# A vision tower's expert layer: 256-row tiles with W1 copied to fixed places by ScalarE, tokens gathered by table, results added into the output by scatter

## The chip, the cores and the metric

One core of one Trainium2 chip runs the whole program as one launch. Five engines work side by side: PE (TensorE, matmuls), DVE (VectorE), ACT (ScalarE), POOL (GpSimd) and SP (SyncE, which only issues DMAs). Each runs its own list of instructions in order, and they wait for one another by semaphores. The metric is the time of one execution on the device in microseconds.

## The reference

The input is 16 images of 3 x 64 x 64. Three stages follow, and each adds to a residual `h` of 16 x 256 tokens x 192 columns:

```python
h = tokens(x)                              # three patch levels, interpolated, fused
h = h + attention(layernorm(h))            # random-feature attention, 12 heads
h = h + ffn(layernorm(h))
# ffn:
v = clip(x @ v_w + v_b, -3, 3)
G = bk_green_diag((-2.0 + v) - 1j)         # two recurrences d = a - 1/c, along 256 tokens, both ways
feats = clip([G.real, G.imag], -10, 10)
probs = softmax(x @ gate_w + gate_b)       # 8 experts; the best two, weights normalised
hidden = gelu(x @ w1[e] + b1[e])           # 192 -> 768
y = hidden @ w2[e] + b2[e]                 # 768 -> 192
ffn = sum_over_best_two(comb * y) + bk_scale * (feats @ out_w + out_b)
```

The expert products are made in float32r with each operand split in a high and a low part: high x high, high x low and low x high are summed in PSUM.

## The kernel before

The program is a row of blocks, one after another, with a barrier between: tokens, attention, experts, output.

**Tokens** (to about 94 us) makes `h` and stores it in `h_dram`.

**Attention** goes over 16 images in a software pipeline: in step i it starts image i, finishes the attention of i-1, does the second layer norm of i-2, and chooses the experts of an image still earlier. For every token it chooses two experts, counts its place among the rows of each, and POOL scatters the normed row, its destination and its gate as 258 floats into `xs_dram` (L456: four indirect DMAs an image). DVE first copies the rows into that form (`keep_rows`, L887 and L888), after the scatter of the image before has landed. Beside it, W1 rows 0 to 127 and all of W2 are loaded image by image and split into high and low parts, by ACT (casts) and POOL (subtractions).

**Experts.** At its start a matmul sums the counts, DVE builds a table (which expert has tile n, and at which row it begins: `ex_i`, `row_i`, L1240 to L1259), SP loads the rest of W1 (rows 128 to 191), ACT and DVE split it, and SP writes padding rows behind each expert's rows, since a tile of 128 rows may reach past them. Then a loop runs over 71 tiles, 128 rows of one expert each. `emit(i)` on PE is: the first layer of tile i (L1134 to L1138, twice five matmuls, 384 columns each: the tile's rows stand still, the weights move), the transposes of tile i+1 (L1120, L1121), the second layer of tile i-1 (L1151 and L1152, six pairs, and the bias, L1153), and six transposes of the gelu's result of tile i (L1161). ACT does one gelu over 768 columns (L1205), the casts to the high parts (L1197, L1219, L1220) and a scaled half of y (L1214). DVE does the low parts (L1287, L1288, L1321, L1325), the sum y (L1317), and in 64 of the tiles four steps of the recurrence (L1299 to L1304). SP loads rows of the next tile; POOL copies the tags and scatters y into `y_dram` (L1085), each token's two rows to places of their own. After the loop DVE makes the green function (L1340 to L1352).

**Output** reads for each image the residual, both y rows of each token and the green function, makes the spectrum's product on PE (L1417), adds the four (L1405, L1431, L1435) and stores the result.

The order in all of this is written by hand; no planner is used.

Of the kernel before, what the change touches and what calls it, by code (L numbers as in the profile page):

```python
# [21 lines left out]
ALU = mybir.AluOpType  # L22
# [3 lines left out]
P = 128  # L26
# [11 lines left out]
REGION = B * T + P  # L38
NSLOT = NE * REGION + P
XW = D + EMB  # L40
ROW = XW + 2
NTILE = 2 * B * T // P + NE - 1
# [26 lines left out]
def tokens_block(nc, a, ident, h_dram):  # L69
# [3 lines left out]
    with ExitStack() as ctx:  # L73
# [20 lines left out]
        hs = sb("hs", [P, B, TJ, D])  # L94
        bank = [ctx.enter_context(nc.psum_tensor(f"tk{i}", [P, 512], F32)) for i in range(8)]
# [6 lines left out]
        h_out = sem("h_out")  # L102
        block = ctx.enter_context(nc.Block())
# [15 lines left out]
        def _(sp):  # L119
# [6 lines left out]
            sp.dma_start(fine[EMB:P], a["up1"].unsqueeze(1).broadcast_to([EMB, B, T])).then_inc(up1_in, 16)  # L126
            for b in range(0, B, 4):
                wait_out(sp, ("h", 8 + b // 2), ("h", 8 + b // 2 + 1))
                sp.dma_start(h_dram[:, b:b + 4], hs[:, b:b + 4].rearrange("p b j d -> p b (j d)")).then_inc(h_out, 16)
            sp.wait_ge(h_out, 16 * (B // 4))  # L130

        @block.gpsimd
        def _(pool):
# [3 lines left out]
                                    pattern=[[-1, P]], channel_multiplier=1).then_inc(const_ready, 1)  # L137
            pool.wait_ge(idx_in, 16)
# [7 lines left out]
            pool.wait_ge(const_ready, 2)  # L146
            nc.gpsimd.memset(top[EMB:P], 0.0).then_inc(zeros_ready, 1)
# [101 lines left out]
        def _(dve):  # L249
            copy_out(dve, 0, lambda o, i: dve.tensor_copy(o, i),  # L250
# [8 lines left out]
def expert_weights(nc, ctx):  # L259
    w = {n: ctx.enter_context(nc.sbuf_tensor("x_" + n, [P, UNITS, UF], F32R)) for n in ("w1h", "w1l")}  # L260
# [4 lines left out]
def attention_block(nc, a, keep, h_dram, h2_dram, xs_dram):  # L265

    ident, count, pot = keep["ident"], keep["count"], keep["pot"]
    w1h, w1l, w2s = (keep[n] for n in ("w1h", "w1l", "w2s"))
    with ExitStack() as ctx:
        sb = lambda n, s, d=F32: ctx.enter_context(nc.sbuf_tensor("a_" + n, s, d))  # L270
        raw_a, raw_c = sb("raw_a", [P, UF]), sb("raw_c", [P, UT, D])
# [11 lines left out]
        wqk_t = sb("wqk_t", [KH, 4, D + 1])  # L283
# [20 lines left out]
        masked = [sb(f"masked{i}", [P, GH, P]) for i in range(2)]  # L304
# [3 lines left out]
        h2 = sb("h2", [P, 2, TJ, D])  # L308
        stats2, mv2, rstd2 = sb("stats2", [P, TJ, 6]), sb("mv2", [P, TJ, 2]), sb("rstd2", [P, TJ])
        xn2 = sb("xn2", [P, TJ, D])  # L310
# [11 lines left out]
        dest = sb("dest", [P, TJ, 2])  # L322
        rows = sb("rows", [P, TJ, 2, ROW])
# [8 lines left out]
            chosen_ready slots_ready prefix_done rows_ready scattered h2_stored dve_step  # L332
            w_done gated tail rows_x rstd1_ready rstd2_ready gate_step count_step place_step norm_step att_step raw_in high low""".split()
        s = {n: sem("b_" + n) for n in names}
        block = ctx.enter_context(nc.Block())
        NSETUP = 15
# [16 lines left out]
        def _(sp):  # L353
            loads = [(omega[h * NF:(h + 1) * NF, h, 0:NF], a["omega_t"]) for h in range(6)]
            loads += [(wqk_t[:], a["wqk_t"]), (wqkv[:, :, 2 * H * HW:], a["wv"]), (w_out[:], a["w_out"]),
# [9 lines left out]
            def emit(i, one, two, tail, choice):  # L365
                if one:
                    if not (isinstance(i, int) and i == 0):
                        wait_apart(sp, s["low"], 2 * i)
                    cut = lambda t: t[:, bass.ds(i, 1)].rearrange("k u f -> k (u f)")
                    sp.dma_start(raw_a[:], cut(a["ew1"][0:P])).then_inc(s["raw_in"], 16)  # L370
                    sp.dma_start(raw_c[:], a["ew2"][:, bass.ds(i, 1)].rearrange("k u f d -> k (u f) d")
                                 ).then_inc(s["raw_in"], 16)
                if one and not (isinstance(i, int) and i == B - 1):
                    if not isinstance(i, int) or i >= 3:
                        sp.wait_ge(s["h2_ready"], i - 2)
                    sp.wait_ge(s["h_in"], 16 * (i + 1))
# [12 lines left out]
        def _(pool):
# [11 lines left out]
            g.iota(dest[:], [[2 * P, TJ], [1, 2]], base=0, channel_multiplier=2,  # L401
# [1118 lines left out]
```

## Time and profile before

| | us |
|---|---|
| median of 3 runs (lowest, highest) | 1025.65 (1022.37, 1028.29) |
| the profiled execution | 1025.63 |
| its span, first to last instruction | 1023.8 |
| attention, by its first and last POOL work | 94 to 568 |
| experts: setup, loop, end | 576 to 612, to 958, to 969 |
| output | 969 to 1024 |

Over the whole span PE is busy 79%, DVE 61%, ACT 35% and POOL 35%. These are means over stages with different limits, so a stage is read for itself: its windows, and in them the instructions in order of time. In a timeline the busy time of a PE matmul is longer than its distance from the next, because matmuls are pipelined; the distance of two starts is what one costs.

### The profile page before, as it was taken

Reading aid. Unit: us, or ns where it says so; the run is one execution under the profiler, and the core shown is the slowest. Engines: PE = TensorE matmul, PEld = TensorE weight load, DVE = VectorE, ACT = ScalarE, POOL = GpSimd, SP = SyncE. Lnnn points to the kernel's source line nnn. Section 1 sums busy time; section 2 is a strip of 40 time slices with the busy share of each in tenths; the row PEclk is TensorE's granted clock in tenths of the full one; section 3 lists DMA queues with packets and bytes.
Section 4 is the critical chain, followed back from the end, with each engine's and each line's share of the span. In section 5 each row is a group of like instructions: output and inputs, shape, how many; then the busy total and the mean of one; then the engine's idle time right before and its main releaser. Section 6 shows DMA issues by size and latency. Waiting matters only on the chain. (4 is left out here: it accounts for less than half of the span.)

```text
span 1023.8 us, 21957 instructions
## 1 busy us (share of the span) xinstructions
PE 806.8 (79%) x4612; PEld 678.9 (66%) x4613; DVE 620.9 (61%) x2662; ACT 358.2 (35%) x709; POOL 356.1 (35%) x694
## 2 busy tenths in 40 slices
PE   4644479989999999999982019999999999999355
PEld 3233257777776767676761019999999999999333
DVE  1022145677777777777655336888888888885333
ACT  1011134444343434343410244544444454454100
POOL 7713212233333333333323202434434434333233
PEclk9567579899898989898975558999999999999755
DMA  6103201111111111111001341111111111111087
GB/s 134 20 6 137 71 29 36 36 57 55 55 55 55 55 55 55 55 55 48 29 29 49 95 114 37 49 50 46 49 50 45 49 50 45 49 50 45 27 262 222
DMA packets 45659, 64.27 MB, mean 63 GB/s; under 512 B 8299, under 2 KB 38437, under 8 KB 45637
## 3 DMA queue, kind: packets, MB, share of 16 engines
q1 hardware_dynamic: 33013, 42.89, 14.4%
q0 software_dynamic: 8208, 17.92, 5.5%
q10 hardware_dynamic: 4416, 3.21, 0.9%
q8 instruction: 10, 0.16, 0.1%
q14 instruction: 12, 0.10, 0.0%
HBM read 37.81 MB, written 26.11 MB: 62 GB/s over the span
## 5 line engine op out<-in xcount | busy, mean ns | idle before, releaser
L1151 PE MATMUL e_yp<-x_w2s,e_hh 128*128 x426 | 133.0, 374 | 8.3 <-issue 3.1
L456 POOL DMA_INDIRECT xs_dram<-a_rows,a_slot x64 | 63.6, 993 | 205.2 <-DVE a_dest L913 190.6
L495 PE MATMUL a_s<-a_qb_t,a_kf_t 128*128 128x512 f32 x192 | 109.6, 700 | 0.9 <-ACT a_kf_t L659 0.9
L1152 PE MATMUL e_yp<-x_w2s,e_hl 128*128 x426 | 106.8, 251 | 0.0
L507 PEld LDWEIGHTS a_ab<-a_values,a_masked 128*128 128x128 f32 x768 | 97.1, 195 | 6.4 <-issue 5.6
L507 PE MATMUL a_ab<-a_values,a_masked 128*128 (+1 forms) x768 | 96.4, 258 | 0.0
L1151 PEld LDWEIGHTS e_yp<-x_w2s,e_hh 128*128 128x128 f32 x426 | 80.0, 188 | 23.3 <-issue 22.3
L743 DVE TENSOR_TENSOR a_masked<-a_s,a_causal 128x512 f32<-128x512 f32 x96 | 64.8, 689 | 31.8 <-PE a_s L495 23.7
L647 ACT ACTIVATE a_feat<-a_feat 128x384 f32<-128x384 f32 x32 | 16.7, 523 | 191.9 <-DVE a_feat L735 191.9
L654 ACT ACTIVATE a_qb_t<-a_r,a_eps_col 32x384 f32<-32x384 f32 x128 | 73.2, 572 | 29.2 <-PE a_r L529 27.9
L1085 POOL DMA_INDIRECT y_dram<-e_y,e_where x71 | 69.9, 985 | 37.2 <-issue 35.9
L1205 ACT ACTIVATE e_fbias<-e_hidden 128x768 f32<-128x768 f32 x71 | 57.6, 812 | 70.2 <-PE e_hidden L1138 69.3
L1152 PEld LDWEIGHTS e_yp<-x_w2s,e_hl 128*128 128x128 f32 x426 | 81.3, 191 | 0.0
L1214 ACT ACTIVATE e_fbias<-e_yp,e_slot_gate 128x192 f32<-128x192 f32 x71 | 29.9, 421 | 99.0 <-PE e_yp L1153 99.0
L495 PEld LDWEIGHTS a_s<-a_qb_t,a_kf_t 128*128 128x128 f32 x192 | 40.4, 229 | 31.5 <-issue 30.0
L1304 DVE SCALAR_TENSOR_TENSOR e_chain_state<-e_chain_state,e_size,e_next_a 48x2 f32<-48x2 f32 x256 | 54.9, 214 | 9.1
L1161 PE MATMUL e_ht<-ident,e_fbias 128*128 128x128 f32 x426 | 58.9, 275 | 0.5 <-ACT e_fbias L1205 0.5
L1321 DVE TENSOR_TENSOR e_hl<-e_ht,e_hh 128x512 fp32r<-128x512 f32 x71 | 49.1, 691 | 15.6 <-ACT e_hh L1219 14.5
L1134 PE MATMUL e_hidden<-x_w1h,e_xh 128*128 x142 | 55.2, 389 | 1.6 <-DVE e_xl L1288 1.6
L514 PE MATMUL a_r<-a_wqkv,a_xn_t 97*128 97x408 f32 (+1 forms) x128 | 53.8, 546 | 0.8 <-ACT a_xn_t L638 0.8
L1417 PE MATMUL o_spec<-o_w,o_gf 3*128 3x192 f32 x64 | 25.9, 561 | 35.2 <-DMA o_gf<-g_dram 35.2
L1138 PE MATMUL e_hidden<-e_w1x,e_xl 66*128 x142 | 49.1, 346 | 0.0
(250 smaller groups left out, 1861.2 us busy)
## 6 DMA issues: line engine op xcount, KB each, us to landing
e_x<-xs_dram SPq DMA_DIRECT2D x71, 129.0 KB, 2.1
o_rows<-y_dram SPq DMA_DIRECT2D x16, 384.0 KB
a_raw_c<-in_ew SPq DMA_DIRECT2D x16, 288.0 KB, 3.0
h_dram<-t_hs SPq DMA_DIRECT2D x4, 768.0 KB, 4.2
a_hb<-h_dram SPq DMA_DIRECT2D x16, 192.0 KB, 2.8
a_raw_a<-in_ew SPq DMA_DIRECT2D x16, 192.0 KB, 2.5
h_dram<-a_h SPq DMA_DIRECT2D x16, 192.0 KB, 1.9
e_raw_w<-in_ew SPq DMA_DIRECT2D x16, 192.0 KB, 3.5
```

The costliest lines, as they stand in the source:

```text
L456: pool.indirect_dma_start(out=xs_dram, in_=rows[:, j, k], in_offset=None, out_offset=bass.IndirectOffsetOnAxis(ap=slot[:, j, k:k + 1], axis=0)
L495: pe.matmul(S[j][:].rearrange("p h t -> p (h t)"), kf_t[:, g, j * P:(j + 1) * P], qb_t[:, g, j].rearrange("p h t -> p (h t)"), start=True, ...
L507: last = pe.matmul(AB[:, o + r * VW:o + (r + 1) * VW], masked[j][:, r], values[:, (i + 1) % 2, j, g * GH + r], start=j == 0, stop=True, sk ...
L654: last = act.activation(qb_t[own, :, j, r], q_t[own], ACT.Identity, bias=eps_col[own, 0:1])
L743: v.tensor_tensor(masked[n % 2][:], S[n % 2][:], causal[:].unsqueeze(1).broadcast_to([P, GH, P]), ALU.mult).then_inc(s["s_out"], 1)
L1085: pool.indirect_dma_start(out=y_dram, in_=y[:], in_offset=None, out_offset=bass.IndirectOffsetOnAxis(ap=where[:, 0:1], axis=0)).then_inc(s ...
L1134: pe.matmul(o, xh[:, 0], w(w1h), start=True, stop=False)
L1151: pe.matmul(Y[:, 0:2 * D], hh[:, f], w(f, 2 * D), start=f == 0, stop=False, skip_group_check=True)
L1152: pe.matmul(Y[:, 0:D], hl[:, f], w(f, D), start=False, stop=False, skip_group_check=True)
L1161: tr = pe.transpose(HT[:, f // 4, (f % 4) * P:(f % 4 + 1) * P], hid[:, f * P:(f + 1) * P], ident[:])
L1205: act.activation(hid[:].rearrange("p (n f) -> p n f", n=2), HID[:, :, 0:HALF], ACT.Gelu_apprx_tanh).then_inc(s["hid_ready"], 1)
L1304: g.scalar_tensor_tensor(out=after, in0=now, scalar=size[:, 0:1], in1=next_a[:, m], op0=ALU.mult, op1=ALU.add).then_inc(s["chain_step"], 1)
```

## The change

A tile now has 256 rows of one expert (`TW`), and there are 39 of them.

*Dispatch.* Attention scatters only a pair (token number, gate), 8 bytes, into a table `tbl_dram`, which the tokens block has filled with padding entries. The normed rows go, once for each token, to `x2_dram`, and the residual straight into the output. `keep_rows` is gone. W1 rows 128 to 191 (`w1s`) are split here too, image by image.

*The experts' loop.* SP loads a tile's entries, and POOL gathers the 256 rows from `x2_dram` by them (two indirect DMAs, four tiles ahead in program order). In the first layer the weights stand still and the tile's 256 rows move, so the hidden rows come out transposed, with b1 as the gelu's bias. The weights of a tile are copied by ACT to one of two fixed places (`w1`) by `stage`. The gelu writes float32; DVE casts it to the high part and subtracts for the low one. POOL scatters y into the output with an addition, one tile's after the other's has landed.

```diff
-            def keep_rows(i):
...
-                    v.tensor_copy(rows[:, :, k, 0:D], xn2[:]).then_inc(s["rows_x"], 1)
...
```

```diff
+            for i in range(NTILE):
+                if i + 4 < NTILE:
+                    gather(i + 4)
+                pool.wait_ge(s["y_ready"], 2 * (i + 1))
+                if i >= 1:
+                    pool.wait_ge(s["y_out"], 32 * i)
+                for j in range(2):
+                    pool.indirect_dma_start(out=out, in_=y[:, j], in_offset=None,
+                                            out_offset=bass.IndirectOffsetOnAxis(ap=tag[:, i % 8, j, 0:1].bitcast(U32), axis=0),
+                                            compute_op=ALU.add).then_inc(s["y_out"], 16)
```

```diff
+            def first(i, par):
+                pe.wait_ge(s["staged"], 3 * (i + 1))
+                pe.wait_ge(s["x_high"], i + 1)
+                pe.wait_ge(s["x_low"], 2 * i + 2)
+                if not (isinstance(i, int) and i == 0):
+                    pe.wait_ge(s["hid_ready"], FT * i)
+                for f in range(FT):
+                    if f >= 4:
+                        pe.wait_ge(s["hid_ready"], FT * i + f - 3)
+                    o = HID[:, f % 4, f // 4]
+                    w = lambda n, k=P: w1[0:k, par, n, f * P:(f + 1) * P]
+                    pe.matmul(o, w(0), xh[:, 0], start=True, stop=False)
+                    pe.matmul(o, w(1), xh[:, 0], start=False, stop=False)
+                    pe.matmul(o, w(0), xl[:], start=False, stop=False)
+                    pe.matmul(o, w(2), xh[:, 1], start=False, stop=False)
+                    pe.matmul(o, w(2, EMB), xl1[:], start=False, stop=True).then_inc(s["hid_done"], 1)
...
+                for f in range(FT):
+                    if f % 2 == 0:
+                        pe.wait_ge(s["hid_high"], 3 * i + f // 2 + 1)
+                        pe.wait_ge(s["hid_low"], 3 * i + f // 2 + 1)
+                    for j in range(2):
+                        c = slice(j * P, (j + 1) * P)
+                        pe.matmul(Y[:, j, 0:2 * D], hh[:, f, c], w(f, 2 * D), start=f == 0, stop=False, skip_group_check=True)
+                        last = pe.matmul(Y[:, j, 0:D], hl[:, f, c], w(f, D), start=False, stop=False, skip_group_check=True)
...
+            for i in range(SPEC0, NTILE):
+                first(i, i % 2)
+                if i + 1 < NTILE:
+                    turn(i + 1, 1 - i % 2, (i + 1) // 2)
+                second(i - 1)
+                if spec_image(i) < B:
+                    spectrum(spec_image(i))
```

```diff
+            def stage(i):
+                if i >= 2:
+                    act.wait_ge(s["hid_done"], FT * (i - 1))
+                e = act.value_load(ex_i[0:1, i:i + 1], min_val=0, max_val=NE - 1)
+                for n, w in enumerate((w1h, w1l, w1s)):
+                    act.copy(w1[:, i % 2, n], w[:, bass.ds(e, 1)].rearrange("p e f -> p (e f)").bitcast(F32)).then_inc(s["staged"], 1)
...
+            def emit(i, front, back_):
                 if front:
-                    act.wait_ge(s["hid_done"], i + 1)
+                    e = act.value_load(ex_i[0:1, bass.ds(i, 1)], min_val=0, max_val=NE - 1)
...
+                        act.wait_ge(s["hid_low"], 3 * i)
+                    for f in range(FT):
+                        act.wait_ge(s["hid_done"], FT * i + f + 1)
+                        act.activation(hid[:, f], HID[:, f % 4, f // 4], ACT.Gelu_apprx_tanh,
+                                       bias=b1[:, bass.ds(e, 1), f]).then_inc(s["hid_ready"], 1)
+                    if not (isinstance(i, int) and i == NTILE - 1):
                         high(i + 1)
                 if back_:
```

```diff
+                if i < NTILE:
+                    for f in range(0, FT, 2):
+                        dve.wait_ge(s["hid_ready"], FT * i + f + 2)
+                        if i:
+                            dve.wait_ge(s["y_half"], 3 * (i - 1) + f // 2 + 1)
+                        g.tensor_copy(hh[:, f:f + 2].rearrange("p f t -> p (f t)"), hid[:, f:f + 2].rearrange("p f t -> p (f t)")
+                                      ).then_inc(s["hid_high"], 1)
+                        dve.wait_ge(s["hid_high"], 3 * i + f // 2 + 1)
+                        g.tensor_tensor(hl[:, f:f + 2].rearrange("p f t -> p (f t)"), hid[:, f:f + 2].rearrange("p f t -> p (f t)"),
+                                        hh[:, f:f + 2].rearrange("p f t -> p (f t)").bitcast(F32), ALU.subtract).then_inc(s["hid_low"], 1)
+                        if f == 0 and i + 1 < NTILE:
```

*Spectrum.* The recurrence is now split in 16 segments that run side by side, in pieces of DVE work in tiles 0 to 18. From tile 22 on each tile's PE work ends with the spectrum of one image; ACT issues the loads of the green function and the stores into `spec_dram`. The output block is gone: after the loop POOL adds `spec_dram` into the output by eight DMAs.

```diff
+            pool.wait_ge(s["y_out"], 32 * NTILE)
+            for k in range(2):
+                pool.wait_ge(spec_out[k], 16 * (B // 2))
+            for k in range(0, 32, 4):
+                cut = slice(k * D, (k + 4) * D)
+                pool.dma_start(out_rows[:, cut], spec_rows[:, cut], accum_op=ALU.add).then_inc(s["added"], 16)
+            pool.wait_ge(s["added"], 16 * 8)
```

ACT in the loop before (one turn; `e_fbias` is the gelu's result and the scaled half of y, `e_hh` the hidden rows' high part):

```order
L1205 ACTIVATE e_fbias<-e_hidden 128x768 [waits f_hidT_done,f_hid_done]
L1194 REGISTER_ALU
L1197 CAST e_xh<-e_xt 128x256 [waits f_hid_done,f_x_turned]
L1213 REGISTER_ALU [waits f_gate_ready,f_y_done]
L1214 ACTIVATE e_fbias<-e_yp,e_slot_gate 128x192 [waits f_y_ready]
L1219 CAST e_hh<-e_ht 128x512 [waits f_y_done,f_hidT_done]
L1220 CAST e_hh<-e_ht 128x256
```

ACT in the loop after (from the cast of the next tile's rows to the last copy, after which the next gelus follow; `e_w` the fixed place of W1, `x_w1h`, `x_w1l` and `x_w1s` its parts):

```order
L1183 CAST e_xh<-e_xt 128x512 [waits f_x_turned]
L1211 ACTIVATE e_y<-e_yp,e_tag 128x192 [waits f_y_out,f_y_done]
L1211 ACTIVATE e_y<-e_yp,e_tag 128x192 [waits f_y_done]
L1188 TENSOR_LOAD e_ex_i [waits f_hid_done]
L1188 ISA x2
L1190 ISA
L1190 COPY e_w<-x_w1h 128x768
L1190 REGISTER_ALU
L1190 COPY e_w<-x_w1l 128x768
L1190 REGISTER_ALU
L1190 COPY e_w<-x_w1s 128x768
```

Between the scaled halves of y, which wait for the second layer, and the next gelu now stand three copies of 768 columns; the casts of the hidden rows are gone from this engine.

PE before, at the end of a tile's work (`e_hl` and `e_hh` are the low and high hidden rows, `e_ht` the transposed ones):

```order
L1152 MATMUL e_yp<-x_w2s,e_hl 128x192
L1153 ISA
L1153 MATMUL e_yp<-e_w1x,e_bias_rows 128x192
L1161 MATMUL e_ht<-ident,e_fbias 128x128 [waits f_hid_high,f_hid_low,f_hid_ready]
L1161 MATMUL e_ht<-ident,e_fbias 128x128 x5
```

PE after, the same place and the start of the next first layer:

```order
L1137 MATMUL e_yp<-x_w2s,e_hl 128x192
L1141 ISA
L1141 MATMUL e_yp<-e_shared,e_two_rows 128x192 x2
L1157 UNCONDITIONAL_BRANCH
L1157 ISA
L1111 ISA [waits f_x_high,f_staged]
L1113 REGISTER_ALU [waits f_x_low]
L1119 MATMUL e_hidden<-e_xh,e_w 128x256 [waits f_hid_ready]
L1120 MATMUL e_hidden<-e_xh,e_w 128x256
```

The transposes of the hidden rows are gone. The first layer now waits for the staged weights, and in it the fifth and sixth block wait for the gelu of this same tile's first two:

```order
L1119 MATMUL e_hidden<-e_xh,e_w 128x256
L1120 MATMUL e_hidden<-e_xh,e_w 128x256
L1121 MATMUL e_hidden<-e_xl,e_w 128x256
L1122 MATMUL e_hidden<-e_xh,e_w 128x256
L1123 MATMUL e_hidden<-e_xl,e_w 128x256
L1119 MATMUL e_hidden<-e_xh,e_w 128x256 [waits f_hid_ready]
L1120 MATMUL e_hidden<-e_xh,e_w 128x256
```

Before, the first layer of a tile had one wait for the tile before; now the wait stands in its midst.

## Rows read from the trace of the kernel before

**Rows 1.** Windows: us; busy of PE, PEld, DVE, ACT, POOL; PEclk, DMA, GB/s.
```profile
94.00:568.00 474.00, 394.27 (x2096) 306.25 (x2096) 297.46 (x1173) 159.67 (x306) 158.18 (x196) 0.82 0.15 49
568.00:612.00 44.00, 1.73 (x6) 1.07 (x7) 17.77 (x40) 16.82 (x22) 5.32 (x19) 0.50 0.44 109
612.00:958.00 346.00, 337.26 (x2195) 318.87 (x2196) 262.21 (x1376) 166.52 (x353) 131.23 (x408) 0.99 0.16 47
970.00:1024.00 54.00, 25.95 (x64) 18.17 (x64) 20.39 (x33) 0.00 (x0) 16.62 (x18) 0.50 0.75 234
```

**Rows 2.** Timeline of PE, loop: start us, us, engine, line, operation, out<-in, count.
```profile
762.53 0.34 PE L1135 MATMUL e_hidden<-x_w1l,e_xh 128*128 x1
762.71 0.34 PE L1136 MATMUL e_hidden<-x_w1h,e_xl 128*128 x1
...
764.12 0.27 PE L1120 MATMUL e_xt<-ident,e_x 128*128 128x128 f32 x1
764.23 0.27 PE L1121 MATMUL e_xt<-ident,e_x 128*128 128x128 f32 x1
764.51 0.43 PE L1151 MATMUL e_yp<-x_w2s,e_hh 128*128 x1
764.78 0.25 PE L1152 MATMUL e_yp<-x_w2s,e_hl 128*128 x1
764.87 0.36 PE L1151 MATMUL e_yp<-x_w2s,e_hh 128*128 x1
...
766.31 0.28 PE L1153 MATMUL e_yp<-e_w1x,e_bias_rows 66*128 x1
```

**Rows 3.** Timeline of DVE: attention's end, table, loop, chain's end [idle before <-releaser].
```profile
543.49 0.36 DVE L887 COPY a_rows<-a_xn 128x384 f32<-128x384 f32 x1 [1.91 <-DMA xs_dram<-a_rows,a_slot]
...
557.08 0.36 DVE L887 COPY a_rows<-a_xn 128x384 f32<-128x384 f32 x1 [4.90 <-DMA xs_dram<-a_rows,a_slot]
...
582.84 0.19 DVE L1259 CAST e_row_i<-e_row_f 1x72 int32<-1x72 f32 x1
...
763.17 0.69 DVE L1321 TENSOR_TENSOR e_hl<-e_ht,e_hh 128x512 fp32r<-128x512 f32 x1 [0.23 <-ACT e_hh L1219]
763.78 0.41 DVE L1325 TENSOR_TENSOR e_hl<-e_ht,e_hh 128x256 fp32r<-128x256 f32 x1
...
963.02 1.74 DVE L1348 RECIPROCAL e_raw_w<-e_raw_w 16x256 f32<-16x256 f32 x1
```

**Rows 4.** Timeline of POOL between attention and experts.
```profile
567.21 0.96 POOL L456 DMA_INDIRECT xs_dram<-a_rows,a_slot  x1 [0.30 <-issue]
575.71 0.10 POOL L1033 MEMSET e_zeros<- 128x1 f32 x1 [7.54 <-POOLq L269]
```

**Rows 5.** DMA issues of the loop: KB each, median us from issue to landing.
```profile
e_x<-xs_dram SPq DMA_DIRECT2D x69, 129.0 KB, 2.1
y_dram<-e_y,e_where POOLq DMA_INDIRECT x70, 2.3
```

**Rows 6.** Timeline of ACT in the setup of the experts.
```profile
578.71 0.30 ACTq L1177 DMA_DIRECT2D e_chains<-in_eb  x1
...
579.94 0.83 ACT L1184 CAST e_w1s<-e_raw_w 128x768 fp32r<-128x768 f32 x1
580.67 0.83 ACT L1185 CAST e_w1x<-e_raw_w 64x768 fp32r<-64x768 f32 x1
```

**Rows 7.** Groups by line, ACT, loop: count, busy us, mean ns, idle us <-releasers.
```profile
L1219 ACT CAST e_hh<-e_ht 128x512 fp32r<-128x512 f32 x71 | 41.6, 587 | 12.4 <-PE e_ht L1161 12.4
L1214 ACT ACTIVATE e_fbias<-e_yp,e_slot_gate 128x192 f32<-128x192 f32 x70 | 29.5, 421 | 95.4 <-PE e_yp L1153 95.4
L1220 ACT CAST e_hh<-e_ht 128x256 fp32r<-128x256 f32 x71 | 26.8, 377 | 0.0
```

**Rows 8.** Windows in attention, columns as in rows 1.
```profile
300.00:307.00 7.00, 5.90 (x52) 5.54 (x51) 6.05 (x30) 5.14 (x11) 0.00 (x0) 0.99 0.00 0
307.00:314.00 7.00, 6.42 (x16) 3.48 (x16) 4.43 (x20) 3.74 (x8) 4.80 (x6) 0.52 0.21 75
```

More of the change, by code:

```diff
@@ L768, in emit @@
                     mask(i, 3)
-                if choice:
-                    keep_rows(i - 1)
                 if tail:
@@ L1163, in _ @@
-            emit(0, True, False, False)
-            emit(1, True, True, False)
-            with pe.Fori(2, NTILE - 1) as i:
-                emit(i, True, True, False)
-            emit(NTILE - 1, True, True, True)
-            emit(NTILE, False, True, True)
+                for c in range(2):
+                    for j in range(2):
+                        last = pe.transpose(XT[:, c, j * P:(j + 1) * P], x[:, par, j, c * P:(c + 1) * P], ident[:])
+                last.then_inc(s["x_turned"], 1)
@@ new lines, in spectrum @@
+            def spectrum(b):
+                pe.wait_ge(g_in[b % 2], 16 * (b // 2 + 1))
+                if b >= 1:
+                    pe.wait_ge(s["spec_copied"], b)
+                for j in range(TJ):
+                    last = pe.matmul(SPEC[:, j * D:(j + 1) * D], gf[:, b % 2, j * P:(j + 1) * P], w_spec[:], start=True, stop=True)
+                last.then_inc(s["spec_done"], 1)
+            turn(0, 0, 0)
+            first(0, 0)
+            turn(1, 1, 0)
+            first(1, 1)
+            turn(2, 0, 1)
@@ new lines, in _ @@
+            second(0)
+            with pe.Fori(1, SPEC0 // 2) as m:
+                for par in range(2):
+                    first(2 * m + par, par)
+                    turn(2 * m + par + 1, 1 - par, m + par)
+                    second(2 * m + par - 1)
+            for i in range(SPEC0, NTILE):
[5 more added lines that the diff above has]
+                    spectrum(spec_image(i))
@@ L1221, in _ @@
-            emit(0, True, False, False)
-            emit(1, True, True, False)
-            with act.Fori(2, NTILE - 1) as i:
-                emit(i, True, True, False)
-            emit(NTILE - 1, True, True, True)
-            emit(NTILE, False, True, True)
+                    for j in range(2):
+                        act.wait_ge(s["y_done"], 2 * (i - 1) + j + 1)
+                        if j == 0 and i >= 2:
+                            act.wait_ge(s["y_out"], 32 * (i - 1))
+                        act.activation(y[:, j], Y[:, j, D:2 * D], ACT.Copy, scale=tag[:, (i - 1) % 8, j, 1:2]
+                                       ).then_inc(s["low_ready"], 1)
@@ new lines, in chain_ratio @@
+            def chain_ratio():
+                now, before = run[:, 1:], run[:, 0:SL]
+                by_c = lambda t: t.rearrange("p c k s -> p k s c")
+                chain(g.tensor_tensor(by_c(prod), before, before, ALU.mult))
+                chain(g.tensor_tensor(inverse, prod[:, 0], prod[:, 1], ALU.add))
+                chain(g.reciprocal(inverse, inverse))
+                chain(g.tensor_tensor(by_c(prod), now, before, ALU.mult))
+                chain(g.tensor_tensor(ratio[:, 0], prod[:, 0], prod[:, 1], ALU.add))
+                chain(g.tensor_tensor(by_c(prod), now, before[:, :, :, ::-1], ALU.mult))
+                chain(g.tensor_tensor(ratio[:, 1], prod[:, 1], prod[:, 0], ALU.subtract))
+                chain(g.tensor_tensor(ratio, ratio, inverse.unsqueeze(1).broadcast_to([LANES, 2, SL, SEG]), ALU.mult))
```

789 lines of the change are left out of this document (329 added, 460 removed).

## The prediction

> **What bounds the kernel now.** I read the table of windows by stage first [rows 1]; in it look at PE's busy time against the length of each stretch. Attention (94 to 568 us) has PE busy 394 of 474 us; the 44 us from 568 to 612 have it busy 1.7 us; the loop over 71 expert tiles (612 to 958) is full, 337 of 346 us at a granted clock of 0.99; and the last 54 us run at 0.75 of the DMA engines with PE at half clock. So the loop pays for every PE instruction, and the two stretches around it pay for latency and bytes. A tile takes 346 / 71 = 4.87 us. Then PE in order of time inside one tile [rows 2]: a 384-column matmul starts 0.18 us after the one before (762.53, 762.71), a 192-column one holds PE 0.09 us (764.78 to 764.87), five pairs of both take 1.44 us (764.87 to 766.31), so 0.288 a pair, and a transpose takes 0.11. The gap from the last transpose to L1151, 764.23 to 764.51, is 0.28 us, 0.17 of it the load of the expert's number.
>
> **The change part by part.** The sum is made in the profiled execution, whose span of 1023.8 us lies 1.8 us under its own time, 1025.63; that is the median of the runs (1025.65), so no correction follows.
>
> *Attention.* Removed are DVE's row copies (keep_rows) with their wait for the scatter of the image before. In the last images that wait was 1.91 and 4.90 us, and with its four copies (0.36 us for the wide one, so some 0.95 in all) the last two images lose over 7 us [rows 3]; I take 6.6 off, with 3 and 8 as ends. Added for each image are one ACT cast of 384 columns, one POOL subtraction, two loads and two more stores on SP; the scatter still issues 64 indirect DMAs of about 1.26 us with their gap [rows 4], now 8 bytes a row. ACT is busy 160 and POOL 158 of 474 us there [rows 1], and that idle time covers it; without the cover the cast costs 16 x 0.5 = 8 us. For the fills in the token stage I take nothing, plus or minus 2. The experts' first POOL instruction then comes at 575.71 - 6.6 = 569.1 [rows 4].
>
> *Setup.* Gone are the 16 casts and 8 subtractions of W1 and the nine stores of padding rows, on which the first load of rows waited. What stays is the table: row_i was written at 583.0, 7.3 us after the block's first instruction [rows 3, 4]. Behind it now stand the tag load (2.1 us to landing, as for the e_x loads, and 0.4 to issue), two indirect gathers (1.26, then 2.3 from issue to landing as the scatters have, [rows 5]), the turn, a cast and two subtractions (2.1), and what is left of three copies (2.2). That puts the first matmul at about 587 instead of 612. Two firsts and one second follow before the first y is done: some 15 us, plus 4 because PE begins at half clock [rows 1], so 606.
>
> *Loop.* 39 tiles of 256 rows replace 71 of 128. On PE a tile needs 30 matmuls of 256 columns, 4 transposes, 12 pairs and 2 bias matmuls. The 256-column price isn't in the trace; on the line through 0.09 us at 192 and 0.18 at 384 it is 0.12 (ends 0.11 and 0.135, which make 10 us over the loop). PE alone: 30 x 0.12 + 4 x 0.11 + 0.17 + 12 x 0.288 + 2 x 0.11 = 7.9 us. The six transposes of the hidden rows are gone, since the first layer now arrives transposed.
>
> But PE does not decide. ACT's own order after it is: two y, three copies of 128x768, six gelus, one cast. The y wait for the end of second(i-1), and the copies behind them do not depend on it but queue there. PE has only four free halves of PSUM in the next first, so its fifth and sixth block wait until ACT comes back to the gelu. The ring, with ACT's starts 0.1 closer than its durations (579.94 and 580.67 are 0.73 apart at 0.83 each, [rows 6]): two y 2 x 0.33 (421 ns at 192 columns, [rows 7]); three copies 3 x 0.73 = 2.20; expert load 0.10; first gelu 0.47 (421 ns and 64 columns more at the 0.82 ns that lie between the 587 and 377 ns casts, [rows 7]); two blocks 10 x 0.12 = 1.20; turn 0.44; load 0.17; second 3.68; handovers 0.30. Sum 9.22 us, against 7.9 for PE alone: PE stands some 1.3 us in every tile. In the 17 tiles with spectrum work ACT also issues two DMAs ahead of its gelus, 0.3 each and a little between [rows 6]: 9.9 us.
>
> DVE's tile: three casts, three subtractions at 0.69, four smaller ones at 0.41: 5.1 us if the 512-column cast from SBUF goes like the copies of 384 columns in 0.36 [rows 3], 5.8 if it costs as much as a subtraction. Both fit in 9.2. The chain's two longest pieces hold a reciprocal of 1.74 us each (256 elements, [rows 3]) and some twelve operations of 0.41 to 0.69; they overrun the free time by 3 us in all. POOL issues four indirect DMAs, 5.0 us of 9.2. The scatter now adds into the output; the trace has only plain scatters, 2.3 us from issue to landing [rows 5]. The next scatter waits for this landing, which has 4 us to spare; an add that lands in 6 us more or less sets the period, 10.2. I take a landing of 2 to 3 us, since the rows are the same size, and keep 6 as the end.
>
> 38 further tiles: 21 x 9.22 + 17 x 9.9 = 362, less 5 (the last two stage nothing), plus 3 for the chain: 360. Last y done 606 + 360 = 966, 8 us after the old loop's end.
>
> *Tail.* Gone is the output block, 970 to 1023.8. Added: the last y, scatter and landing, 7 us, and then 3.1 MB of spectrum added from DRAM into the output by eight DMAs. No row shows such a DMA. The output block moved 234 GB/s [rows 1]: 3.1 MB counted once is 13 us; counted three times, as two reads and a write, 40. I take 20, nearer the first end, since the old block also waited between its transfers. By the Trainium skill ("DMA: Bandwidth & Descriptors", Anatomy of one DMA) a DMA from GpSimd costs a fixed 2.0 us and its bytes at 436 GB/s; an estimate by this page would be 9 us for the eight in a row and bring the end 11 us forward. No run here shows it for an adding DMA.
>
> End: 966 + 7 + 20 + 1 = 994, and 1.8 around the span: **996 us**.
>
> **The rivals.**
> 1. *PE is the bound after all.* If the copies ran before the y became ready, the ring would lose 2.2 us, and a tile would take 8.1 (8.5 late). That is 45 us less over the loop: 951. Against it: the copies stand behind the y in ACT's order, and ACT issues in order. Chance 0.10.
> 2. *The clock falls (slower than before).* In attention PE was granted 0.99 in one stretch, then 0.52 in the next while busy 6.4 of 7 us [rows 8], though the first was busy too, with small matmuls. The new loop leaves PE idle over a second in every tile, at the same place, which the old one did not. If the mean over the loop is 0.85, a tile takes 10.15 and 10.8, 36 us more in all: 1032. It decides from a period of about 10.0 in the middle (30 us over 38 tiles), so a mean clock near 0.87. Against it: between the gaps the matmuls are wide and dense, as in the loop that kept 0.99. The Trainium skill has a section for it ("TensorE: Matmul & The Clock Gate", A second HAM failure mode: psum-queue depth-cycling): short idles between groups of matmuls that cycle through PSUM banks made the clock swing. By that page this loop, which cycles four banks, would go this way; the trace agrees for attention but not for the old loop, which had no such gaps. Chance 0.13.
> 3. *The adding DMAs are slow.* Landing in 6 us makes the tiles 10.2 and 10.5 and the end 8 us later: 1037. For it: an add must read what it writes. Against: 128 rows of 768 bytes are little, and nothing else presses on the DMA engines in the loop (share 0.16). Chance 0.10, with the tail alone at 40 us (1016) inside my forecast's upper end.
> 4. *Several small overruns* (attention's cast uncovered 8, tail 40, handovers 0.1 longer a tile 4): 1020 to 1030, no change. Chance 0.07.
>
> **How the numbers follow.** The forecast holds 0.60, and its own range is 978 to 1016. Within 0.5% (5 us, about what can be told from no change) lies rival 4 and the rim of 2 and 3: 0.09. Slower: most of 2 and 3, 0.20. Faster: the forecast, rival 1 and what is left, 0.71. The range reaches into rival 1 and over 2 and 3's centres: 955 to 1038.
>
> **What would show it.** In the new profile: the first wide matmul near 587; tiles 9.2 us apart in the middle; PE's wait inside the first layer put down to ACT's gelu and about 1 us long; ACT's copies 0.83 us, directly behind the y; DVE waiting for PE, not the other way; the granted clock at 1.00 through the loop. A period at 8.1 with no PE wait for the gelu shows rival 1; a clock below 0.9 in the loop rival 2; ACT or POOL waiting for the result's scatter rival 3. A DVE that PE waits for, or an attention stretch that isn't some 7 us shorter, would break the sum in a place I counted as covered.

## The result, and the profile after

The changed kernel takes 1070.16 us (median of 10 runs, 1061.44 to 1077.96), the kernel before 1023.85 (10 runs, 1021.79 to 1030.38). Three runs of the changed kernel, 1076.85 and more, count as slow; the fast ones alone give a ratio of 1.0423, 95% interval 1.0384 to 1.0462. I had forecast 996, faster. The profiled execution took 1054.79 us (span 1053.1) at a mean granted clock of 0.86; the other runs had 0.83 to 0.85, so the profile shows the mildest of them.

The windows by stage, which answer to [rows 1], and below them four stretches of 5 us from the loop; columns as there:

```profile
94.00:568.00 474.00, 394.67 (x2096) 306.50 (x2096) 285.01 (x1109) 169.61 (x322) 174.09 (x213) 0.82 0.16 47
568.00:600.00 32.00, 12.99 (x41) 9.23 (x41) 7.95 (x23) 11.04 (x17) 10.32 (x18) 0.50 0.15 29
600.00:1000.00 400.00, 396.17 (x2244) 323.53 (x2244) 213.36 (x505) 227.71 (x440) 191.57 (x144) 0.97 0.29 49
1000.00:1053.00 53.00, 20.58 (x124) 17.37 (x122) 9.67 (x21) 6.69 (x16) 16.71 (x15) 0.73 0.48 81
800.00:805.00 5.00, 3.94 (x27) 3.48 (x26) 4.80 (x10) 1.91 (x5) 2.04 (x2) 1.00 0.42 73
805.00:810.00 5.00, 5.00 (x18) 3.63 (x18) 1.90 (x5) 2.66 (x6) 2.48 (x2) 0.61 0.15 15
810.00:815.00 5.00, 5.00 (x19) 4.10 (x19) 0.00 (x0) 1.87 (x4) 0.82 (x2) 0.50 0.30 30
815.00:820.00 5.00, 5.00 (x29) 4.47 (x28) 3.62 (x8) 1.07 (x3) 1.90 (x2) 0.87 0.20 52
```

In the loop PE is busy 396 of 400 us: it waits for next to nothing. I had forecast that it would stand 1.3 us in every tile. It now issues 2244 matmuls in 400 us, 5.6 a us, where the old loop issued 6.3 [rows 1], though its first layer had 384 columns a matmul and the new one has 256; so they cost more than I had them cost. In the last three stretches the clock falls to half with PE busy in every moment; a pause of 1.06 us, in which PE waited for VectorE, lies before them.

PE in order of time inside a first layer (start us, us, engine, line, operation, out<-in, rows*columns of the weights, moving operand, count):

```profile
761.98 0.39 PE L1119 MATMUL e_hidden<-e_xh,e_w 128*128 128x256 f32 x1
762.20 0.28 PE L1120 MATMUL e_hidden<-e_xh,e_w 128*128 128x256 f32 x1
762.32 0.28 PE L1121 MATMUL e_hidden<-e_xl,e_w 128*128 128x256 f32 x1
762.44 0.28 PE L1122 MATMUL e_hidden<-e_xh,e_w 128*128 128x256 f32 x1
762.64 0.38 PE L1123 MATMUL e_hidden<-e_xl,e_w 64*128 64x256 f32 x1
762.96 0.39 PE L1119 MATMUL e_hidden<-e_xh,e_w 128*128 128x256 f32 x1
...
770.68 0.25 PE L1137 MATMUL e_yp<-x_w2s,e_hl 128*128 x1
770.86 0.46 PE L1141 MATMUL e_yp<-e_shared,e_two_rows 64*128 x2
771.25 0.39 PE L1119 MATMUL e_hidden<-e_xh,e_w 128*128 128x256 f32 x1
```

Read the distances of the starts. L1120 to L1121 to L1122: 0.12 us each, the price I had put on all thirty. But into the matmul of 64 rows it is 0.20, out of it 0.32, and one further 0.22. The excess is 0.08 + 0.20 + 0.10 = 0.38 us a block, so a block takes 0.98 instead of 0.60. The two bias matmuls at the tile's end (L1141) have 64 rows too. The same fifth matmul of the old kernel, in PE's timeline of before, had 66 rows and no excess (0.18, 0.17):

```profile
762.89 0.34 PE L1137 MATMUL e_hidden<-e_w1s,e_xh 128*128 x1
763.07 0.34 PE L1138 MATMUL e_hidden<-e_w1x,e_xl 66*128 x1
763.24 0.34 PE L1134 MATMUL e_hidden<-x_w1h,e_xh 128*128 x1
```

ACT's timeline in the same tile, which answers to [rows 6, 7]:

```profile
761.00 0.73 ACT L1211 ACTIVATE e_y<-e_yp,e_tag 128x192 f32<-128x192 f32 x2 [3.10 <-PE e_yp L1141]
761.73 0.83 ACT L1190 CAST e_w<-x_w1h 128x768 fp32r x1
762.47 0.83 ACT L1190 CAST e_w<-x_w1l 128x768 fp32r x1
763.21 0.83 ACT L1190 CAST e_w<-x_w1s 128x768 fp32r x1
763.94 1.66 ACT L1202 ACTIVATE e_hid<-e_hidden,e_b 128x256 f32<-128x256 f32 x4
766.10 0.47 ACT L1202 ACTIVATE e_hid<-e_hidden,e_b 128x256 f32<-128x256 f32 x1 [0.51 <-PE e_hidden L1123]
...
771.25 0.73 ACT L1211 ACTIVATE e_y<-e_yp,e_tag 128x192 f32<-128x192 f32 x2 [3.10 <-PE e_yp L1141]
```

Copies and gelus have the prices I gave them, and ACT waits for PE: 3.10 us before the y, 0.51 before the last gelus. From y to y it is 10.25 us. The marks ahead of the loop and the tail (start us, us, and so on):

```profile
569.77 0.31 POOL L1042 MEMSET e_wide<- 128x256 f32 x1 [7.49 <-POOLq L283]
...
588.90 0.58 PE L1119 MATMUL e_hidden<-e_xh,e_w 128*128 128x256 f32 x1 [3.59 <-ACT e_w L1190]
...
1031.05 6.87 POOL L1085 DMA_DIRECT2D result<-spec_dram  x8 [2.20 <-DMA result<-e_y,e_tag]
```

The first two answer to [rows 4] and to my 569.1 and 587; the last begins the spectrum's eight adding DMAs, which take 22.0 us to the span's end.

I had put 4 us on PE's beginning at half clock. The clock stays at half from the first wide matmul (588.90) to about 615, through two whole first layers, though PE waits for only 1.65 us of that; it rises in the second layer that follows. A window of the changed kernel, and one of e1 (the first experiment below), where the clock has risen at 591.5, still inside the first of these layers:

```profile
607.00:614.00 7.00, 7.00 (x25) 5.66 (x25) 0.00 (x0) 2.27 (x5) 0.55 (x1) 0.50 0.00 0
```

```profile
592.00:600.00 8.00, 5.98 (x49) 5.57 (x48) 5.33 (x15) 6.53 (x13) 1.90 (x2) 1.00 0.12 33
```

### The profile page after: what moved, and what is told of

It reads as the page before. It is cut to its first block and busy times, and to the rows that moved or that the text cites. A ratio compares the mean times of both kernels' runs of the same rounds, so it can differ in the third digit from the quotient of the medians.

```text
span 1053.1 us, 17001 instructions
## 1 busy us (share of the span) xinstructions
PE 868.5 (82%) x4751; PEld 689.6 (65%) x4752; DVE 533.3 (51%) x1689; ACT 429.8 (41%) x821; POOL 436.3 (41%) x440
## 5 line engine op out<-in xcount | busy, mean ns | idle before, releaser
L1077 POOL DMA_INDIRECT result<-e_y,e_tag x78 | 125.4, 1608 | 145.0 <-DVE e_y L1403 133.1
L1393 DVE CAST e_hh<-e_hid 128x512 fp32r<-128x512 f32 x117 | 52.1, 445 | 192.9 <-PE e_yp L1137 181.0
L478 POOL DMA_INDIRECT tbl_dram<-a_entry,a_slot x64 | 63.5, 993 | 199.7 <-DVE a_token L926 162.1
L1202 ACT ACTIVATE e_hid<-e_hidden,e_b 128x256 f32<-128x256 f32 x234 | 104.3, 471 | 67.6 <-PE e_hidden L1123 66.1
L1065 POOL DMA_INDIRECT e_x<-x_dram,e_tag x78 | 81.8, 1049 | 100.6 <-PE e_xt L1105 81.9
L1119 PE MATMUL e_hidden<-e_xh,e_w 128*128 128x256 f32 x234 | 93.5, 400 | 7.4 <-ACT e_w L1190 5.2
L1123 PE MATMUL e_hidden<-e_xl,e_w 64*128 64x256 f32 x234 | 93.0, 398 | 0.0
L1396 DVE TENSOR_TENSOR e_hl<-e_hid,e_hh 128x512 fp32r<-128x512 f32 x117 | 81.1, 693 | 4.0
L1119 PEld LDWEIGHTS e_hidden<-e_xh,e_w 128*128 128x128 f32 x234 | 45.1, 193 | 40.8 <-issue 9.3
L1121 PE MATMUL e_hidden<-e_xl,e_w 128*128 128x256 f32 x234 | 67.4, 288 | 0.0
L1120 PE MATMUL e_hidden<-e_xh,e_w 128*128 128x256 f32 x234 | 67.4, 288 | 0.0
```

Of the source, the lines that this page charges most:

```text
L1065: pool.indirect_dma_start(out=x[:, i % 2, j], out_offset=None, in_=x2_dram, in_offset=bass.IndirectOffsetOnAxis(ap=tag[:, i % 8, j, 0:1].b ...
L1077: pool.indirect_dma_start(out=out, in_=y[:, j], in_offset=None, out_offset=bass.IndirectOffsetOnAxis(ap=tag[:, i % 8, j, 0:1].bitcast(U32) ...
L1119: pe.matmul(o, w(0), xh[:, 0], start=True, stop=False)
L1120: pe.matmul(o, w(1), xh[:, 0], start=False, stop=False)
L1121: pe.matmul(o, w(0), xl[:], start=False, stop=False)
L1123: pe.matmul(o, w(2, EMB), xl1[:], start=False, stop=True).then_inc(s["hid_done"], 1)
```

## The experiments

**e1_fifth_128.** The fifth matmul gets 128 rows; the lower half of its moving operand is zero.

```diff
-        xl1 = sb("xl1", [EMB, TW], F32R)
+        xl1 = sb("xl1", [P, TW], F32R)
...
+            g.memset(xl1[:].bitcast(F32), 0.0).then_inc(s["consts"], 1)
...
-                    pe.matmul(o, w(2, EMB), xl1[:], start=False, stop=True).then_inc(s["hid_done"], 1)
+                    pe.matmul(o, w(2), xl1[:], start=False, stop=True).then_inc(s["hid_done"], 1)
...
```

> The fifth matmul of each block of the first layer takes 128 rows instead of 64 (the lower half of its moving rows is zero, so the sum is the same); nothing else changes. Theory A (a matmul of 64 rows between matmuls of 128 rows costs about 0.38 us, because PE has to change over before and after it): a block of five starts 0.60 us after the one before instead of 0.98, PE alone would need about 8.0 us a tile, and then ACT's ring of the prediction decides: 9.2 to 9.5 us in the middle and about 10 late, span about 1013. Theory B (the rate of the 256-column matmuls is what was mispriced): blocks stay at 0.98, span stays near 1053. Theory C (the loss is the clock, the shapes don't matter): blocks 0.98 at full clock, and only the time at half clock could change.

Measured: 985.65 us (984.72 to 986.36), ratio to before 0.9628 (0.9582 to 0.9674). The profiled span falls from 1053.1 to 983.5. PE's timeline:

```profile
706.04 0.28 PE L1120 MATMUL e_hidden<-e_xh,e_w 128*128 128x256 f32 x1
...
706.51 0.28 PE L1124 MATMUL e_hidden<-e_xl,e_w 128*128 128x256 f32 x1
706.63 0.28 PE L1120 MATMUL e_hidden<-e_xh,e_w 128*128 128x256 f32 x1
...
708.80 0.39 PE L1120 MATMUL e_hidden<-e_xh,e_w 128*128 128x256 f32 x1 [0.84 <-ACT e_hid L1203]
```

Its loop as one window:

```profile
600.00:950.00 350.00, 326.97 (x2326) 304.62 (x2325) 217.94 (x510) 217.62 (x445) 194.13 (x146) 1.00 0.33 57
```

Blocks are 0.59 us apart, and now PE waits for ACT's gelu before its fifth block, as forecast. Tiles are 9.1 to 9.2 us apart (forecast 9.22). The span is 30 us under the 1013 that I expected: the first y comes 13 us earlier than in the changed kernel, and the late tiles, those with spectrum work, take 9.1 instead of 10. Adding 64 rows of zeros to each of 234 matmuls thus made the kernel 84 us faster in the medians.

**e5_fifth_96.** The same with 96 rows (`xl1` and `w(2, 96)`).

> As the first experiment, with 96 rows in the fifth matmul instead of 128 (rows 64 to 95 are zero). Theory A as a change-over at 64 rows or fewer: as with 128 rows, blocks 0.59 us, tiles 9.1 us, span about 984. Theory A as a change-over at any row count but 128: blocks stay at 0.98, tiles 10.25, span about 1053.

Measured in a single run: 989.5 us, tiles of 9.18. So 96 rows behave as 128 do, and the old kernel's 66 did too (there with 384 columns); the only sizes tried that cost the excess are 64 and, below, 3.

**e2_grouped.** 64 rows are kept, but the short matmuls of four blocks, then of two, are put behind their long ones: two excursions (going over to 64 rows and back) in a first layer instead of six.

```diff
-                for f in range(FT):
+                for group in (range(0, 4), range(4, FT)):
+                    for f in group:
...
+                    for f in group:
+                        pe.matmul(o(f), w(f, 2, EMB), xl1[:], start=False, stop=True, skip_group_check=True).then_inc(s["hid_done"], 1)
```

> The same matmuls with 64 rows, but put together: four blocks' matmuls of 128 rows, then their four of 64 rows, then the same for the last two blocks. So two changes to 64 rows and back in a tile instead of six. Theory A (the change-over costs): about 1.5 us less a tile on PE, 10.25 to 8.8, and with the later gelus perhaps 9.3 to 9.6; span 1015 to 1030. Theory A2 (64 rows are slow by themselves): period stays at 10.25 or rises since the gelu waits longer; span 1053 to 1060.

Measured: 1010.21 us (1003.75 to 1013.75), ratio 0.9879 (0.9825 to 0.9932), tiles of 9.40 in the middle. PE's timeline:

```profile
709.85 0.28 PE L1123 MATMUL e_hidden<-e_xh,e_w 128*128 128x256 f32 x1
710.05 0.74 PE L1125 MATMUL e_hidden<-e_xl,e_w 64*128 64x256 f32 x4
711.43 0.39 PE L1120 MATMUL e_hidden<-e_xh,e_w 128*128 128x256 f32 x1 [0.64 <-ACT e_hid L1204]
```

One takes 0.38 us (L1123 in the changed kernel) and four in a row 0.74, so they start (0.74 - 0.38) / 3 = 0.12 apart, like long ones. A matmul of 64 rows isn't slow; going over to it and back is. The Trainium skill ("TensorEngine Tiling (Array Packing)", Key Properties) says that a change of the tiling mode drains TensorE. No mode is asked for in this kernel, so that the change of rows is such a change is my reading, and no run shows a drain as such; the trace fits it, with 0.38 us for going and coming back.

**e3_128_early and e4_early_only.** ACT's three copies are put ahead of the y in its order, with 128 rows (e3, on top of e1) and with 64 (e4).

```diff
+                if i + 2 < NTILE:
+                    stage(i + 2)
                 if back_:
...
                 emit(i, i < NTILE, i > 0)
-                if i + 2 < NTILE:
-                    stage(i + 2)
```

> As the first, and ACT copies the weights of tile i+2 before it takes up y of tile i-1 instead of behind it. Theory A with the prediction's ring: the copies leave the ring, PE alone decides: 8.0 to 8.2 us in the middle, 8.9 to 9.1 late, span about 970. If ACT's order never mattered: the same as the first.

> ACT's copies before y, as in the third, with the fifth matmul left at 64 rows. Theory A: PE is the bound at 10.25 us a tile, so nothing changes, span 1050 to 1056. The prediction's ring as the bound: 1 to 2 us a tile less, span 980 to 1010.

Measured: e3 961.73 us (961.33 to 965.59), ratio 0.9406 (0.9358 to 0.9455); e4 1068.6 (1067.36 to 1070.99), 1.0438 (1.0385 to 1.049). Windows of e3, then of e4:

```profile
600.00:940.00 340.00, 321.58 (x2344) 305.75 (x2342) 220.46 (x517) 223.63 (x449) 210.45 (x153) 0.99 0.36 60
650.00:750.00 100.00, 96.60 (x709) 92.76 (x709) 80.69 (x195) 71.09 (x142) 69.45 (x48) 0.98 0.36 56
```

```profile
650.00:700.00 50.00, 50.00 (x297) 41.23 (x296) 28.81 (x80) 32.01 (x60) 26.60 (x20) 1.00 0.29 46
850.00:861.00 11.00, 11.00 (x40) 8.94 (x41) 1.08 (x4) 5.30 (x10) 4.73 (x4) 0.55 0.25 39
861.00:872.00 11.00, 11.00 (x64) 8.97 (x63) 4.52 (x10) 4.89 (x11) 4.00 (x4) 0.99 0.30 58
```

With 128 rows the tiles shrink to 8.0 us, PE busy 97%: ACT's ring had been the bound in e1. With 64 rows the same move does next to nothing (10.17 a tile), since PE is the bound there: by the rows of one matmul it is worth 24 us or none. And e4 shows what the mildest profile of the changed kernel may well have hidden (its other runs, at mean clocks like e4's 0.838, have no profile): five stretches of 10.2 us at half clock in the loop (one at 851.0 to 861.2, above). The first follows a pause of 1.2 us behind the recurrence's long piece. The other four lie in late tiles, with PE busy without a gap before and in them, and make a tile 15.5 us instead of 11.1. All five begin inside a first layer and end in the second layer behind it. They are why e4's span, 1067.9, lies above the 1050 to 1056 expected. In e1, e3 and e5 there are one or two short ones (e1: 0.57 from 763 to 766), behind the recurrence's pauses.

**e6_chain_spread.** On e3: the recurrence's two long pieces are cut into five and given to tiles of their own, the earlier steps moved up.

```diff
...
-                if 15 <= i <= 16:
-                    chain_run(i - 15)
-                if i == 17:
-                    chain_ratio()
-                if i == 18:
-                    chain_green()
+                if 12 <= i <= 13:
+                    chain_run(i - 12)
+                if 14 <= i <= 15:
+                    chain_ratio(i - 14)
+                if 16 <= i <= 18:
+                    chain_green(i - 16)
```

> As the third (128 rows, early copies), with the recurrence's work cut finer: three steps a tile in tiles 1 to 6, four carries in 8 to 11, and its two long pieces in two and three parts. Theory (the two long tiles, 12.3 and 10.3 us of 8.0, are DVE's long pieces, 6.6 us together, and the fall of the clock comes from the pause they make): both tiles come down to 8 to 8.5, no fall, 5 to 7 us less, span 953. If the two tiles stay long, their cause is where the unrolled part of PE's program begins, or ACT's wait for the green function.

Measured: 956.24 us (955.92 to 958.73), ratio 0.9328 (0.93 to 0.9357). The two tiles of 12.31 and 10.31 us in e3 (from y to y) become at most 8.6. Its loop as one window:

```profile
600.00:930.00 330.00, 323.32 (x2362) 307.15 (x2360) 223.33 (x523) 225.24 (x452) 206.22 (x148) 1.00 0.37 62
```

The clock stays at 1.00 with PE busy 323 of 330 us (119.6 of 120 from 800 to 920), so a full PE alone doesn't bring the falls of e4.

**e8_spec_64.** On e6: the spectrum's matmuls, 3 rows, get 64 (the added rows of the moving operand, `w_wide`, are zero), the size of the bias matmuls right ahead of them.

```diff
+        w_wide = wide[0:EMB, 0:D]
...
-        gf = wide[0:3, 2 * T:4 * T].rearrange("p (n t) -> p n t", n=2)
+        gf = wide[0:EMB, 2 * T:4 * T].rearrange("p (n t) -> p n t", n=2)
...
-                    last = pe.matmul(SPEC[:, j * D:(j + 1) * D], gf[:, b % 2, j * P:(j + 1) * P], w_spec[:], start=True, stop=True)
+                    last = pe.matmul(SPEC[:, j * D:(j + 1) * D], gf[:, b % 2, j * P:(j + 1) * P], w_wide, start=True, stop=True)
```

> As e6_chain_spread, with the spectrum's matmuls on 64 rows (3 real ones, the rest zero weights), right behind the bias matmuls that have 64 rows too. Theory A: the change-over from 64 to 3 rows goes, 0.2 to 0.4 us in each of 16 tiles, 3 to 6 us in all. If the spectrum's 0.89 us are passes of the matmul itself: no change.

Measured: 953.57 us (951.96 to 955.24), ratio 0.9298 (0.9268 to 0.9328). The late tiles go from 8.89 to 8.72 us, as expected of one change-over less, from 64 to 3 rows. This version beats both kernels.

**e7_plain_writes, e9_plain_scatter, e10_plain_tail.** On e3: DMAs that overwrite instead of adding, in both places (e7), in the scatters alone (e9), in the last eight alone (e10). Overwriting scatters leave the residual and one expert of each token out of the sum, overwriting last DMAs all but the spectrum.

```diff
-                                            out_offset=bass.IndirectOffsetOnAxis(ap=tag[:, i % 8, j, 0:1].bitcast(U32), axis=0),
-                                            compute_op=ALU.add).then_inc(s["y_out"], 16)
+                                            out_offset=bass.IndirectOffsetOnAxis(ap=tag[:, i % 8, j, 0:1].bitcast(U32), axis=0)).then_inc(s["y_out"], 16)
...
-                pool.dma_start(out_rows[:, cut], spec_rows[:, cut], accum_op=ALU.add).then_inc(s["added"], 16)
+                pool.dma_start(out_rows[:, cut], spec_rows[:, cut]).then_inc(s["added"], 16)
```

> As the third, without the additions in the DMAs: the scatters of y and the last eight DMAs overwrite, so the residual and one of the two experts are left out of the sum. Rival 3 (adding DMAs are slow and bind): tiles and tail get shorter, by up to 1 us a tile. My account: tiles stay at 8.0 (PE bound), the scatter's instruction falls from 1.6 to about 1.0 us, and the eight DMAs take 12 to 15 us instead of 22, so the span is 8 to 11 us less, about 950.

> e3_128_early with the scatter of y overwriting instead of adding; the last eight DMAs still add. It leaves the residual and one expert of each token out of the sum. If overwriting scatters are what made the loop of e7_plain_writes slower (DVE's first cast 1.2 us late on average), tiles 9 to 10 us up to tile 19 here too, about 982. If that was something of the one run: tiles 8.0, about 960.

> e3_128_early with the last eight DMAs overwriting instead of adding; the scatter of y still adds. The output is then the spectrum alone. The loop as in e3_128_early, 8.0 and 8.9 us; the tail 5 us shorter than its 22, as in e7_plain_writes: about 956.

Measured: e7 979.21 us (one run), e9 985.77 (two runs, 984.98 and 986.57; ratio 0.9606, 0.9537 to 0.9674), e10 953.99 (two runs, 951.32 and 956.66; ratio 0.9296, 0.9207 to 0.9385). The tail of e3, then of e10, POOL's timeline:

```profile
937.60 6.86 POOL L1086 DMA_DIRECT2D result<-spec_dram  x8 [2.07 <-DMA result<-e_y,e_tag]
```

```profile
939.36 4.31 POOL L1086 DMA_DIRECT2D result<-spec_dram  x8 [2.21 <-DMA result<-e_y,e_tag]
```

From there to the end of the span (959.6 and 954.9) it is 22.0 and 15.5 us: adding costs 6.5 us there (23.7 in e9 and 16.9 in e7). In the loop adding is not what costs: with overwriting scatters (one issue 0.99 us instead of 1.61) e7 and e9 are *slower*, tiles of 8.4 to 11.3 ahead of the recurrence's long ones. VectorE's first cast of a tile, which in e3 starts 0.13 to 0.14 us after PE has read its buffer free, starts 1.4 to 2.9 us after it there in nearly all of these tiles, though nothing that its wait names is late. POOL has begun to issue the next two gathers by then; in e3 it is still issuing a scatter. Timelines of e3, then of e9, POOL and DVE, with PE's fourth pair, which frees the buffer at its end (642.53 and 619.30), ahead of them:

```profile
642.28 0.25 PE L1138 MATMUL e_yp<-x_w2s,e_hl 128*128 x1
...
641.53 1.64 POOL L1078 DMA_INDIRECT result<-e_y,e_tag  x1 [0.30 <-PE e_xt L1106]
...
642.67 0.43 DVE L1394 CAST e_hh<-e_hid 128x512 fp32r<-128x512 f32 x1 [1.78 <-PE e_yp L1138]
```

```profile
619.05 0.25 PE L1137 MATMUL e_yp<-x_w2s,e_hl 128*128 x1
...
619.01 0.98 POOL L1066 DMA_INDIRECT e_x<-x_dram,e_tag  x1 [0.30 <-issue]
620.30 0.96 POOL L1066 DMA_INDIRECT e_x<-x_dram,e_tag  x1 [0.30 <-DMA result<-e_y,e_tag]
...
622.23 0.43 DVE L1393 CAST e_hh<-e_hid 128x512 fp32r<-128x512 f32 x1 [4.52 <-PE e_yp L1137]
```

**e11_late_gather.** e9 with the gathers put behind that cast.

```diff
                 if i + 4 < NTILE:
+                    pool.wait_ge(s["hid_high"], 3 * i + 4)
                     gather(i + 4)
```

> The kernel of e9_plain_scatter (scatters overwrite, so the residual and one expert's share are left out) in which GpSimd issues the two gathers of tile i+4 only after VectorE's first cast of tile i+1. In e9_plain_scatter that cast started 1.5 to 2.9 us after TensorE had freed its buffer, while both gathers were being issued (0.98 us each); in e3_128_early, with the longer adding scatters, it started 0.13 us after. Theory (the two gathers' issue on GpSimd and VectorE's first cast stand in each other's way when they meet): with the gathers behind the cast the lag returns to about 0.13 us, the tiles to 8.0 us in the middle, and the time to 955 to 963 us, as with the adding scatters. Rival (the overwriting scatters themselves, or their landing, delay the loop): the order of the gathers changes nothing, tiles 9 to 10 up to tile 19, 982 to 988 us.

Measured: 962.38 us (two runs, 962.25 and 962.5), ratio 0.939 (0.9309 to 0.9472), tiles of 8.1 to 8.35 in the middle. POOL's and DVE's timelines, with PE's fourth pair:

```profile
642.38 0.25 PE L1138 MATMUL e_yp<-x_w2s,e_hl 128*128 x1
...
642.83 0.43 DVE L1394 CAST e_hh<-e_hid 128x512 fp32r<-128x512 f32 x1 [1.77 <-PE e_yp L1138]
...
643.53 1.31 POOL L1066 DMA_INDIRECT e_x<-x_dram,e_tag  x1 [1.48 <-DMA result<-e_y,e_tag]
```

The cast starts 0.2 us behind its buffer, and the 23 us are back, with a wait added and the scatters as in e9. So it is shown that the gathers' place ahead of the cast costs these 23 us; by which path is not. The Trainium skill ("SBUF — State Buffer", Who interferes with whom) says that a cast from SBUF to SBUF and a GpSimd operation can shut each other out for a whole instruction; the trace agrees only in part. In e9 above the cast starts 0.97 us after the second gather's issue has ended (621.26), in two of e9's tiles 0.13 us behind its buffer while the first gather is being issued (679.85 to 680.83 in one), and in e3 in the midst of a scatter's issue. No run changed the path itself.

## Why the prediction was wrong, point by point

*The step that failed* is the loop's sum for PE, "30 x 0.12": the price of 256 columns was right (0.12 measured), but I gave it to the six matmuls of 64 rows as well. Each costs 0.38 us more: 6 x 0.38 = 2.28, and 7.9 + 2.28 = 10.2, measured 10.25. So close a sum is partly luck, since two smaller errors cancel: the bias matmuls, 64 rows as well, take 0.48 us instead of 0.22, and the transposes with the load of the expert's number 0.41 (766.88 to 767.29) instead of 0.61. So "PE does not decide" fell with it: PE at 10.25 passes ACT's ring at 9.22. e1, e2 and e5 isolate it. It was to be suspected: the diff turns a matmul of 66 rows into one of 64, and I read the columns of a tile's form, not its rows.

*What it cost.* The adding DMAs of the tail start at 1031.05 instead of my 973, 58 us late: 11.5 before the first y (617.5 instead of 606: two first layers with change-overs, both at half clock, while e1's clock rises inside the first of them; its first y is at 604.2), 25.2 in the 21 tiles of the middle and 21.0 in the 17 late ones. In the middle 21 x 1.03 = 21.6 is the period; the other 3.6 are the recurrence's two pieces and the fall of the clock at 805, above the 3 that I had for the chain. With 1 us more in the tail that is the 59 us between 996 and 1054.8; the median lies 15 further up, where the mean clock is lower.

*The late tiles* had two errors. Rival 1's 8.5 against 8.1 puts 0.4 us of PE on the spectrum's matmuls; late tiles are 0.84 longer than middle ones, partly by another change-over (e8). And the two DMA issues on ACT that were to lengthen the ring to 9.9 cost nothing: late tiles of e1 take 9.1, like the middle ones.

*What held.* The experts' first POOL instruction (569.1; 569.77), the first wide matmul (587; 588.9), copies, gelu (0.47) and VectorE's cast (0.447, inside the 0.36 to 0.69 that I allowed), VectorE not waited for but for the chain's two pieces and once in the last tile, and the tail (20; 22.0), which was luck in part, as 20 was picked between 13 and 40. The ring was right but hidden: e1 has the tile (9.1 to 9.2) and the wait for the gelu (0.84; forecast 1.3) that I described, and takes 985.65 against the 996; from its first y on its 21 middle tiles take 196.3 us against the 196.6 of the sum, and the late ones 10.5 less than forecast. So the forecast was that of another kernel, one with 128 rows in one matmul.

*The rivals.* Rival 1, PE as the bound at 8.1, is what e3 reaches once both the rows and ACT's order are changed; in the changed kernel PE is the bound, for another reason. Rival 2 came true in part: the clock does fall in the loop. But its mechanism, PE idle in every tile ("over a second" there should read over a microsecond), does not explain it: in e4's four late falls PE has no gap, and e1, which stands 0.84 us in each of 17 tiles in a row and cycles the same banks, keeps 1.00 in them. The short falls, e4's first and the one in the changed kernel's profile do follow a pause, that of the recurrence. The section of the Trainium skill that I weighed there ("TensorE: Matmul & The Clock Gate", A second HAM failure mode: psum-queue depth-cycling) reports such swings for short idles between groups that cycle through PSUM banks; for e1 the trace does not agree. e4 has the long falls and e3, which differs by the rows of the fifth matmul alone, has one short one; e6 is as busy and has none. So the change-overs bring the long falls, as they keep the clock down at the start; why was not found. Rival 3 falls: adding in the loop binds nothing. The sum given for it is 2 us off (21 x 0.98 + 17 x 0.6 + 8 on 996 is 1035, not 1037), which changes nothing.

## What to carry to other kernels

Read the rows of a matmul's form as well as its columns, and price each change to 64 rows and back, not each matmul: either fill the short ones up with zeros or put them together. A list of prices by columns makes the loop's bound look safe when it isn't; before forecasting that an engine waits, ask which of its instructions have no like in the trace. When a DMA or another off-path instruction gets shorter, look at what its successor now runs into.

## What the runs showed of the hardware that was not expected

- Filling a matmul from 64 to 128 rows with zeros makes PE's stretch shorter: 0.59 us a block instead of 0.98, with 96 rows as good as 128, and 66 without the excess in the old kernel.
- A loop in which PE waits for next to nothing lost its clock when its first layers had change-overs (e4: five stretches at half clock, 0.55 in the window 850 to 861). One with waits of 0.84 us in 17 tiles in a row kept it (e1: 1.00 from 600 to 950), and so did a full one without these change-overs (e6: 1.00 from 600 to 930). The same change-overs held the clock at half for 26 us at the loop's start (588.9 to about 615), while e1's rose inside the first of its first layers.
- An adding scatter's issue holds POOL 1.61 us instead of 0.99, and eight adding DMAs of 384 KB between places in DRAM take 22.0 to 23.7 us against 15.5 to 16.9 overwriting.
- Shorter issues on POOL made the kernel 24 us slower (e3 to e9), because two gathers were then issued ahead of VectorE's cast; moving them behind it gave 23 us back.
